# Three unused gaps in SBUF that move the split weights, the lanes' rows and the split rows of a graph layer with 30 feed-forward steps

## The edit

Three tiles that nothing reads or writes are declared, of 416, 96 and 864 bytes a partition. By the change's description `w_high`, `T` and `v_high0` begin at multiples of 1024 bytes with them. Counted back, `w_high` and `w_low` began 608 bytes past such a multiple before, `T`, `h_next` and `x_cur` 512 bytes past one, and `v_high` and `v_low` 672 bytes past one. All that is declared between the first gap and `T` (`gat_even`, `gat_odd`, `hot`, the attention part's buffers) moves by 416 bytes: `gat` and `hot` from a multiple of 64 bytes to 32 past one. `w_kv_high`, `w_agg` and `w_mix`, declared ahead of the gaps, stay where they are, 32 past a multiple of 64. No instruction is added or removed.

```diff
         w_plus = sb("w_plus", [128, 2, D])
+        sb("gap_weights", [128, 104])
         w_high = sb("w_high", [128, 2, D], F32R)
         w_low = sb("w_low", [128, 2, D], F32R)
...
         first.close()
 
+        sb("gap_rows", [128, 24])
         T = sb("T", [128, ROUND, D])
         h_next = sb("h_next", [128, ROUND, D])
...
         z_rs = sb("z_rs", [128, 2])
 
 
+        sb("gap_split", [128, 216])
         kept = ExitStack()
         a_x += [kept.enter_context(nc.sbuf_tensor(f"a_x{b}", [128, A_DEEP, D], F32)) for b in range(A_RING - A_KEPT, A_RING)]
         kept.close()
```

## The program it belongs to

```python
xn = _layernorm(x, axis=-1)
x = x + _L0_gnn_ref(xn, edge_index, edge_weight, W_gnn) + _L0_mix_ref(xn, ...)   # relu(segment sum), linear attention
x = x + _L0_ffn_ref(_layernorm(x, axis=-1), ln_w, ln_b, W, b)

def step(h, _):                      # _L0_ffn_ref scans this 30 times
    h = h + 0.01 * jnp.tanh(h)
    h = h * jax.nn.sigmoid(h)
    h = _layernorm(h, ln_w, ln_b)
    h = jnp.einsum('bsc,dc->bsd', h, W) + b
    return (h, None)
```

## Where the time went without the edit

| | |
|---|---|
| time, median of 3 | 4143.0 us (4142.67 to 4146.54) |
| profiled execution | 4145.36 us, its span 4143.5 us |
| TensorE (PE) busy | 3910.7 us, 94% |
| VectorE (DVE) busy | 3784.0 us, 91% |
| ScalarE (ACT) busy | 3442.3 us, 83% |
| GpSimd (POOL) busy | 3181.7 us, 77% |
| granted TensorE clock | 0.996 of full speed |

### One profiled run, no edit

The page is one execution under the profiler, slowest core; times in us unless marked ns, Lnnn a source line. Parts: engine busy times, 40 slices in busy tenths (PEclk is TensorE's granted clock), DMA queues, the critical chain, the costliest instruction groups (busy, mean ns, idle before and its releaser), DMA issues.

```text
span 4143.5 us, 83930 instructions
## 1 busy us (share of the span) xinstructions
PE 3910.7 (94%) x29240; PEld 3677.0 (89%) x29240; DVE 3784.0 (91%) x7431; ACT 3442.3 (83%) x5127; POOL 3181.7 (77%) x3679
## 2 busy tenths in 40 slices
PE   0899989999999999999999999999999999999999
PEld 0788879989898999999999999999999999899998
DVE  5788778999989999999999999999999999999998
ACT  5333278888888999999899999989999999999998
POOL 2777788888888888888888888888888886455554
PEclk9999999999999999999999999999999999999999
DMA  8555322222223222222322222232222221100000
GB/s 297 162 160 152 111 83 79 78 77 80 78 80 96 82 79 82 75 79 81 98 80 82 74 81 81 76 102 82 75 82 79 81 76 44 52 1 1 1 1 26
DMA packets 215404, 340.37 MB, mean 82 GB/s; under 512 B 79161, under 2 KB 152503, under 8 KB 214995
## 3 DMA queue, kind: packets, MB, share of 16 engines
q0 software_dynamic: 80768, 219.99, 18.5%
q1 hardware_dynamic: 118366, 82.88, 6.8%
q10 hardware_dynamic: 15860, 32.15, 2.3%
HBM read 298.20 MB, written 36.65 MB: 81 GB/s over the span
## 4 chain that ended last, share of the span: by engine, by line
PE 51%; DVE 31%; ACT 9%; POOL 6%; issue 3%; DMA 1%; ACTq 0%; DVEq 0%; SPq 0%; POOLq 0%
PE MM L1418 26%; PE TR L1410 10%; PE AGG L1327 9%; DVE st L1142 7%; DVE v_low L1181 6%; DVE T L1167 6%; ACT T L741 3%; DVE hot L1050 3%; POOL gat_even L537 3%; PE XB L1339 2%; ACT v_high L755 2%; ACT T L746 2%; DVE ve L1147 2%; POOL rs L520 1%; DVE k_n L1082 1%
## 5 line engine op out<-in xcount | busy, mean ns | idle before, releaser
L537 POOL DMA_INDIRECT gat_even<-xn_d,src_cur x1496 | 1500.6, 1003 | 399.9 <-issue 348.9
L1418 PE MATMUL MM<-w_high,v_high 128*128 128x256 f32 x5880 | 1706.3, 290 | 0.0
L1418 PE MATMUL MM<-w_high,v_low 128*128 128x256 f32 x5880 | 1643.4, 279 | 0.0
L1418 PE MATMUL MM<-w_low,v_high 128*128 128x256 f32 x5880 | 1643.2, 279 | 0.0
L1418 PEld LDWEIGHTS MM<-w_low,v_high 128*128 128x128 f32 x5880 | 1113.4, 189 | 0.0
L1418 PEld LDWEIGHTS MM<-w_high,v_high 128*128 128x128 f32 x5880 | 1110.5, 189 | 0.0
L1418 PEld LDWEIGHTS MM<-w_high,v_low 128*128 128x128 f32 x5880 | 1106.5, 188 | 0.0
L746 ACT ACTIVATE T<-T,sh,rs 128x256 f32<-128x256 f32 x2042 | 1078.3, 592 | 5.0 <-DVE sh L1152 5.0
L1142 DVE BATCH_NORM_STATS2 st<-T 128x6 f32<-128x512 f32 x1470 | 969.0, 700 | 121.8 <-ACT T L741 118.4
L755 ACT ACTIVATE v_high<-TR 128x1024 fp32r<-128x1024 f32 (+1 forms) x750 | 758.0, 1011 | 228.4 <-PE TR L1410 217.9
L1181 DVE SCALAR_TENSOR_TENSOR v_low<-TR,v_high 128x1024 fp32r<-128x1024 f32 (+1 forms) x750 | 896.6, 1195 | 26.4 <-ACT v_high L755 25.0
(11 more groups left out here) (187 smaller groups left out, 2631.0 us busy)
## 6 DMA issues: line engine op xcount, KB each, us to landing
gat_even<-xn_d,src_cur POOLq DMA_INDIRECT x1496, 2.9
a_x<-in_x SPq DMA_DIRECT2D x24, 512.0 KB, 7.3
xn_d<-a_x ACTq DMA_DIRECT2D x24, 512.0 KB, 5.3
out_rows<-x_cur SPq DMA_DIRECT2D x23, 512.0 KB
a_x<-xn_d ACTq DMA_DIRECT2D x20, 512.0 KB, 4.0
x_n<-xn_d SPq DMA_DIRECT2D x80, 128.0 KB, 2.3
x_d<-x SPq DMA_DIRECT2D x80, 128.0 KB
x_cur<-x_d SPq DMA_DIRECT2D x20, 512.0 KB, 3.9
```

Of the source, the lines that this page charges most:

```text
L537: pool.indirect_dma_start(gat[gathered_in(j)][c][:], None, xn_d, bass.IndirectOffsetOnAxis(ap=src_cur[j % 2][:, c:c + 1], axis=0)).then_in ...
L1418: last = mm(MM[b][0:R, t // 2, t % 2 * D:(t % 2 + 1) * D], rows_, w, start=k == 0, stop=k == len(products) - 1)
```

## Measured

New time over old: 1.0043, so close to no change.

The changed kernel takes 4162.35 us (median of 8 launches, 4160.95 to 4163.88), against 4144.55 us before (median of 8): a ratio of 1.0043, 95% interval 1.0032 to 1.0054, or 17.8 us. The predicted 4142 us and its range up to 4153 us are missed.

What follows compares the result with a forecast made beforehand. TensorE and VectorE were taken to bound the steady part together, with ScalarE sharing the limit at the end. Address effects summed to 0 us, leaving an unchanged 4142 us, range 4070 to 4153 us.

Steps and rivals of the forecast that it cites:

- No instruction changes, so only the length of instructions can move the time: Whole kernel: time can move only if an SBUF address changes how long an instruction takes.
- the split matmuls matter most: Among moved tiles the split weights matter most: 3 x 5880 matmuls, or 735 groups of 24, stream them.
- no row shows an address to cost anything, so that the sum is 0 us: All moved tiles: no profile row shows an address costing anything; sum 0 us, unchanged 4142 us likeliest, within 0.2% chance 0.48.
- a gain as its only alternative: Split matmuls: the fp32r stream depends on its start, about 60 us or perhaps 30 us gained; faster by over 0.2% 0.38.
- The row behind it: fp32 matmuls: four, half at least with w_agg 32 past a multiple of 64, take 0.86 us, as with aligned gat_even.
- groups of 24 take 2.83 us in one place and 2.74 us in another at the same addresses: Split matmul groups: something changing at run time decides at least part of the few per cent lost, not the address alone.
- The forecast gain from alignment towards 2.56 us: Split matmul groups fall towards 2.56 us: 735 x 0.27 is 198 us of TensorE work, about 60 us let through.
- The way named to a slower kernel, gathered rows leaving their multiples of 64: gat_even and hot leave multiples of 64; their 2992 matmuls paying 5% would add 32 us; slower had chance 0.14.
- The 4170 us named: Whole kernel: approximate end time if the matmuls of gat_even and hot paid 5% for lost alignment.
- the 32 us of that sum: Matmuls of gat_even and hot: 2992 of 0.215 us, paying 5% more, would add 32 us.
- VectorE, 95% busy, lets through a third at most of what TensorE gains: Steady part: of 198 us less TensorE work, VectorE would let through a third at most, about 60 us.

## Afterwards

### Why the prediction was wrong

**The cause of the 17.8 us.** In each of the 17,640 split (fp32r) matmuls of the feed-forward part TensorE streams a split weight, and the trace shows the load of the next block of split rows at the same time. How soon the next matmul starts depends on the distance between the two tiles' SBUF addresses. Before the change it was 64 bytes modulo 128, and such matmuls started 116.35 ns apart on average; the change, by putting both tiles on multiples of 1024 bytes, made it 0, and they start 119.63 ns apart. Together they take 53.8 us more of TensorE's time, the rest of its work 6.1 us less, and of these 47.7 us about a third reaches the end. Moving only the weights (4165.05 us, ratio 1.0045) or only the split rows (4165.75 us, 1.0047) costs the same as the whole change: the distance is then 32 modulo 128, and the matmuls start 119.8 and 119.9 ns apart. Moving both so that it stays 64 costs nothing (4144.86 us, 0.9992), with the weights on their multiple of 1024. So the weights' alignment in itself neither helped nor hurt. That the two addresses decide together is shown; that it is their difference, and not another function of both, is the simplest rule that fits the eight layouts tried, and not more.

**"No instruction changes, so only the length of instructions can move the time", and the split matmuls matter most: right.** All that moved is in the distance of these matmuls.

**That no row shows an address to cost anything, so that the sum is 0 us: the step that failed.** The term for the addresses of the split matmuls was put at nothing, with a gain as its only alternative; it measured 53.8 us more of TensorE's time and 17.8 us of the kernel's. The row behind it was one of fp32 matmuls, which take 215 ns for the same 256 columns, with weights 32 past a multiple of 64. It said nothing of fp32r matmuls, which take 116, and it looked at one operand's start, where two streams run side by side. That such fp32 matmuls don't mind the distance either is seen in the changed kernel: for `w_agg` and `w_mix` by `xb_t` it went from 32 to 64 modulo 128, and four matmuls take 0.86 us in both, as do four of the gathered rows by `hot`, at a distance of 0.

**That groups of 24 take 2.83 us in one place and 2.74 us in another at the same addresses, so that something at run time decides: half right, and drawn on wrongly.** The two groups compared belong to neighbouring units, which use the two buffers of the split rows in turn, 4096 bytes apart; but both kinds occur about as often in either buffer (35% and 36% short). Both do stand side by side at one layout, in all five tried with a distance of 64 modulo 128. But a speed that varies at fixed addresses doesn't exclude that the addresses set which speeds are possible: in the other three layouts both are gone, and every burst takes about 2.87 us. What picks 2.74 or 2.83 us was not tried, but it isn't chance. In the trace of before, from the second of the five rounds up to 3500 us, a short burst is a matter of the unit's place in the loop of 15 units (three steps of five lanes): at eight places 21 to 29 of 29 or 30 bursts are short, at the other seven 0 or 1. After 3500 us, with the graph part over, not one of 156 is. In other layouts of the same distance modulo 128 other places are short, at a distance of 192 only four of the 15. Which of the things that differ from place to place decides is not shown.

**The forecast gain from alignment towards 2.56 us: wrong.** Split weights and split rows on multiples of 1024 gave the longest bursts.

**The way named to a slower kernel, gathered rows leaving their multiples of 64: wrong mechanism, near size.** With these, the one-hot weights and the lanes' rows moved alone the kernel took 4142.89 us, a ratio of 0.9991. The 4170 us named (4142 and the 32 us of that sum would be 4174) were near the measured 4162 us by accident.

**That VectorE, 95% busy, lets through a third at most of what TensorE gains: held, in the other direction.** The fraction was named without a working, so its fit is in part luck. The trace has 47.7 us more TensorE work and a span 15.9 us longer, a third of it. Most of the rest filled TensorE's waits, which fell by 29.3 us ahead of the transposes. In the last 600 us, where VectorE and ScalarE are the limit as much, the longer bursts cost nothing.

The Trainium skill's page SBUF — State Buffer, section "Who interferes with whom", says that TensorE has two SBUF read ports, one for the moving operand and one for the weight load, "independent". These runs don't show where the two streams meet, but they do show that they aren't independent in time: only the addresses of the two operands were changed against each other, and each matmul came 3.3 ns later after the one before. The measurement decides.

What stays open: a distance of 96 modulo 128 was not tried for these tiles. The attention part's fp32r matmuls (`w_kv_high` by `k_high` and the like, 512 columns) went from 64 to 96 by the change, and the median distance of their starts stayed 235 ns, so 96 did no harm there; with twice the columns a load this says little of the split matmuls. Nor is it shown which part of the memory the two streams share.

### What to carry to other kernels

Where TensorE is busy nearly all the time with fp32r matmuls and a weight load for each, look at the addresses of the two operands together: at a distance of 64 bytes modulo 128 this kernel ran 0.4% faster than at 0 or 32, and rounding both tiles' starts to a multiple of 1024 is what made the distance 0. When a tile is added ahead of one of the two, such a shift can cost 18 us in 4144 though nothing else changes; the starts of consecutive matmuls in the trace show it before anything else does. And of a stretch that two engines bound together, expect only part of a change in one engine's work to reach the end: a third here.

### What the runs showed of the hardware

- A matmul of 256 fp32r columns, each with its weight load of 128x128, starts on average 113.7, 117.7 or 119.6 to 119.9 ns after the one before at a granted clock of 1.00, where 256 columns at 2.4 GHz would be 106.7 ns. The first two occur at a distance of 64 modulo 128 between the operands' addresses, the last at 0 and 32. No two of them start less than 113 ns apart.
- The longest value builds up within a burst: in the changed kernel the distances average 117.5 ns behind the second matmul and 120.0 ns from its tenth on. Three matmuls of the changed kernel late in the run, at a DMA share of 0.03:

```profile
3700.90 0.28 PE L1421 MATMUL MM<-w_low,v_high 128*128 128x256 f32 x1
3701.02 0.28 PE L1421 MATMUL MM<-w_high,v_low 128*128 128x256 f32 x1
3701.14 0.28 PE L1421 MATMUL MM<-w_high,v_high 128*128 128x256 f32 x1
```

- So the DMA traffic of the gathers isn't needed for it: over the last 650 us, at a DMA share of 0.03, the changed kernel's bursts still average 119.68 ns, against 117.78 ns before, where all are of the longer kind.
- The duration that the page gives for such a matmul moves with it (290 to 293 ns), but only slightly; the distance of starts is the clearer reading.
